# One cross-attention and feed-forward layer on eight cores: the calls of four engines in another order

## The chip, the cores and the metric

The kernel runs on the 8 cores of one Trainium2 chip. Each core takes 8 of the 64 sequences and all weights, and the cores exchange nothing. The time is that of the slowest core in device microseconds (us). Each core has five engines with an instruction stream of their own: TensorE (PE) for matmuls and transposes, the vector engine (DVE), the scalar engine (ACT), GpSimd (POOL), and SyncE (SP), which here only starts DMAs. An engine runs its calls strictly in the order in which they are written and waits on semaphores for those of others.

## The reference

For each sequence of 128 tokens and 256 features, with `LN` a layer norm without weights:

```
q = LN(x); k = v = ctx
ig, fg = gates of [q, k, v], 8 heads each                # [8, S]
cs = cumsum(log_sigmoid(fg))
log_D = cs[:, None] - cs[None, :] + ig[None, :], masked to the lower triangle
m = max(log_D, -1);  D = exp(log_D - m)
C = (q k^T / sqrt(32)) * D                               # per head
h = (C / (max(|sum C|, exp(-m)) + 1e-6)) v
x = x + LN(h) * ln_scale
y = LN(x), quantised per token to 8 bits                 # act_quant
h = conv3(y @ ternary(w1)^T) + conv_b                    # depthwise, along the tokens
x = x + quantised(silu(h)) @ ternary(w2)^T
```

The weights are rounded to -1, 0, 1 times their mean magnitude, in the kernel.

## The kernel before

Every engine has one block in the source: definitions of its calls (a call is a small function of some instructions with its waits), then one long hand-written list of calls, and this list is the order. PE has 146 calls, ACT 153, POOL 45, DVE 197. SP's list isn't touched.

The work goes in three stages that overlap.

*Gates (up to some 28 us).* `turn_qk(u)` (PE, L389) transposes a pair of sequences of context or normed x, `copy_qk(u)` (ACT, L760) takes it out of PSUM, `gate(u)` (PE, L403) adds it into the gates. u = 0 to 3 belong to sequences 0 to 3 (first the two context pairs, then the two of x), u = 4 to 7 to sequences 4 to 7. `log_sigmoid(g)` (ACT, L801 to L806) and DVE's `gate_min`, `gate_sums`, `gate_max`, `gate_parts(g)` make the running sums and maxima of a group of four; `spread_parts(g, c)` (DVE, L1298) and SP's key transfers (L336) put them where PE needs them; `floor_logs`, `floor_of`, `turn_floor`, `floor_rows(g)` go from DVE to ACT, PE and DVE and make exp(-m). `spread_heads(i)` (ACT, L793) lays the queries of sequence i out by head in a ring of four buffers. The start also has `clear`, `make_selectors` (DVE), `fill_keys`, `fill_rows` (ACT), `rstd_x` and `copy_vals` (POOL, L1104 and L1115).

*Cells (some 24 to 68 us), sequence i, half c of the heads.* `exponents(i, c)` (PE, L450 to L469) writes log_D to one of two banks, `decays(i, c)` (ACT, L844) takes its exponential, `score(i, c)` (PE, L479) writes q k^T, `weigh(i, c)` (DVE, L1315) multiplies both, `values(i)` (PE, L493) multiplies by v and the ones. DVE then does `row_sum`, `normaliser`, `inverse`, `cell_rows`, `cell_stats`, `cell_moments`, `weigh_cell(i)`, and `finish_cell(i)` (POOL up to sequence 4, then DVE) adds the residual. `values(i + 1)` waits for `cell_rows(i)`, as there is one bank for a cell. Beside this go the weights: `sum_weights` (ACT, L818), `total_weights` (PE), `weight_factors` (DVE), `round_weights(w)` (ACT, L823, 128x2048 each), `cut_weights(w)` (DVE, L1256), `turn_weights(w, k)` (PE, L430) and `copy_weights(w, k)` (ACT, L837). Two buffers for the decays and two banks for them let ACT run at most two sequences ahead.

*Feed-forward (some 52 us to the end).* `mid_stats`, `mid_moments`, `max_mid`, `scale_mid`, `dequantise_mid` (DVE), `rstd_mid`, `low` (POOL), `norm_mid`, `quantise_mid`, `high`, `copy_xt` (ACT) and `turn_ffn_in` (PE) make the quantised input in two half-precision parts. The hidden layer runs in three groups of sequences, (0 to 3), (4, 5), (6, 7), in eight chunks c: `hidden(q, c)` (PE, L527), `middle_tap(q, c)` (ACT, L877), then the two other taps of the convolution, `left_tap` (DVE, L1423) and `right_tap` (DVE, L1430) or `right_part` (ACT) with `add_right` (POOL). `turn_hidden(i, half)` (PE), `silu(i, half)` (ACT, L894), `token_max`, `token_scale` (DVE), `quantise(i)` (POOL), `turn_back(i, half)` (PE, L564), `round_back(i, half)` (ACT, L903), `ffn_out(i)` (PE, L581) and `finish(i)` (DVE, L1461) end it, and SP stores the rows. `keep_warm`, `stream_decay` and `stream` are matmuls whose results nobody reads.

ACT's functions are in two tables: one for exponential and logarithm, loaded at the start (L912), and one for SiLU, loaded with `load_silu()` (L909); copies are in both.

## Time and profile before

| | us |
|---|---|
| median of 2 runs | 117.28 (116.38 to 118.18) |
| the profiled execution, own time | 116.48 |
| its span, slowest core | 114.7 (other cores 113.2 to 114.6) |
| PE busy | 101.9 (89%) |
| ACT busy | 95.7 (83%) |
| DVE busy | 90.2 (79%) |
| POOL busy | 54.1 (47%) |

The span runs from the first to the last instruction on the core; the own time is what the run itself reports. The granted clock of TensorE is 1.00 of full speed in the whole profile. Idle time is the span less the busy time, and of an engine that others wait for it is what an order can win; the rows further down say in which stretch it lies.

### The profile page before, as it was taken

Reading aid. Unit: us, or ns where it says so; the run is one execution under the profiler, and the core shown is the slowest. Engines: PE = TensorE matmul, PEld = TensorE weight load, DVE = VectorE, ACT = ScalarE, POOL = GpSimd, SP = SyncE. Lnnn points to the kernel's source line nnn. Section 1 sums busy time; section 2 is a strip of 40 time slices with the busy share of each in tenths; the row PEclk is TensorE's granted clock in tenths of the full one; section 3 lists DMA queues with packets and bytes.
Section 4 is the critical chain, followed back from the end, with each engine's and each line's share of the span. In section 5 each row is a group of like instructions: output and inputs, shape, how many; then the busy total and the mean of one; then the engine's idle time right before and its main releaser. Section 6 shows DMA issues by size and latency. Waiting matters only on the chain.

```text
span 114.7 us, 2147 instructions; the slowest of 8 cores (113.2 to 114.7 us)
## 1 busy us (share of the span) xinstructions
PE 101.9 (89%) x693; PEld 74.9 (65%) x693; DVE 90.2 (79%) x242; ACT 95.7 (83%) x185; POOL 54.1 (47%) x97
## 2 busy tenths in 40 slices
PE   0995989996999999999999999898878899998990
PEld 0994866744837688458968466266556687997880
DVE  1524941862999988998999899999999999998141
ACT  0895299999999998984999998799999999996540
POOL 7817850000000776976987613566135938440600
DMA  1989997100000000000000000000000000011222
GB/s 15 220 200 324 324 315 125 14 4 3 3 1 3 9 2 0 0 3 0 0 0 6 0 3 0 0 0 0 6 0 0 0 3 0 6 41 50 91 91 97
DMA packets 7187, 5.62 MB, mean 49 GB/s; under 512 B 2680, under 2 KB 6904, under 8 KB 7176
## 3 DMA queue, kind: packets, MB, share of 16 engines
q1 hardware_dynamic: 7072, 5.43, 17.1%
q10 hardware_dynamic: 104, 0.05, 0.5%
q8 instruction: 6, 0.10, 0.4%
q14 instruction: 5, 0.04, 0.1%
HBM read 4.39 MB, written 1.05 MB: 47 GB/s over the span
## 4 chain that ended last, share of the span: by engine, by line
PE 38%; DVE 30%; ACT 12%; DMA 8%; POOL 4%; issue 4%; SPq 0%; DVEq 0%; POOLq 0%
DMA ctx_rows<-in_ctx 8%; ACT q_heads L793 7%; PE score L479 6%; PE bank L564 6%; PE bank L493 6%; DVE hid L1423 6%; PE bank L581 5%; DVE hid L1430 3%; ACT qk L760 3%; DVE mx L1437 3%; DVE cmat L1315 3%; DVE xn L1412 2%; PE hidden L527 2%; PE bank L403 2%; PE bank L547 2%
## 5 line engine op out<-in xcount | busy, mean ns | idle before, releaser
L493 PEld LDWEIGHTS bank<-vals,cmat 128*128 128x128 f32 x128 | 15.3, 192 | 1.2 <-issue 0.5
L1103 POOL TENSOR_SCALAR ve<-mv 128x1 f32<-128x1 f32 (+2 forms) x14 | 3.0, 217 | 27.0 <-DVE mv L1359 24.1
L479 PE MATMUL score<-q_heads,qk 128*128 128x512 f32 x32 | 15.6, 603 | 0.0
L493 PE MATMUL bank<-vals,cmat 128*128 128x33 f32 x128 | 15.2, 273 | 0.0
L793 ACT ACTIVATE q_heads<-qk 32x256 f32<-32x256 f32 x32 | 13.2, 412 | 0.4
L527 PE MATMUL hidden<-xt,w1t 128*128 128x256 f16 (+1 forms) x64 | 11.5, 312 | 1.8 <-DVE hid L1430 1.1
L1158 POOL TENSOR_SCALAR tok<-tok,q 128x1024 f32<-128x1024 f32 x8 | 8.9, 1122 | 8.4 <-DVE q L1448 8.4
L1315 DVE SCALAR_TENSOR_TENSOR cmat<-score,decay 128x512 f32<-128x512 f32 x16 | 10.8, 683 | 2.1 <-ACT decay L844 1.8
L1104 POOL TENSOR_TENSOR rs<-ve,half_neg 128x1 f32<-128x1 f32 (+2 forms) x14 | 11.7, 834 | 1.2
L1153 POOL TENSOR_TENSOR hid<-hid,right 128x254 f32<-128x254 f32 (+1 forms) x9 | 7.2, 804 | 10.0 <-DVE hid L1423 10.0
L903 ACT ACTIVATE hq<-bank 128x512 f16<-128x512 f32 x16 | 9.3, 612 | 3.1 <-PE bank L564 3.0
L527 PEld LDWEIGHTS hidden<-xt,w1t 128*128 128x128 f16 x64 | 5.6, 97 | 7.3 <-DVE hid L1423 2.7
L877 ACT ACTIVATE hid<-hidden,conv_bias,tap 128x256 f32<-128x256 f32 (+1 forms) x16 | 10.0, 651 | 0.4 <-PE hidden L527 0.2
L1437 DVE TENSOR_REDUCE mx<-tok 128x2 f32<-128x1024 f32 x8 | 9.7, 1211 | 0.5 <-ACT tok L894 0.5
L564 PE MATMUL bank<-ident_f,tok 128*128 128x128 f32 x64 | 9.0, 274 | 0.4 <-ACT hq L903 0.3
L1423 DVE SCALAR_TENSOR_TENSOR hid<-hidden,tap,hid 128x254 f32<-128x254 f32 (+1 forms) x16 | 9.0, 570 | 0.0
L479 PEld LDWEIGHTS score<-q_heads,qk 128*128 128x128 f32 x32 | 5.4, 190 | 4.4 <-issue 4.0
L351 PE MATMUL bank<-ident_f 128*128 128x128 f32 x28 | 5.6, 391 | 2.9 <-POOL ident_h L1079 2.9
L564 PEld LDWEIGHTS bank<-ident_f,tok 128*128 128x128 f32 x64 | 7.2, 141 | 1.1 <-issue 0.7
L351 PEld LDWEIGHTS bank<-ident_f 128*128 128x128 f32 x28 | 5.4, 301 | 2.9 <-POOL ident_h L1079 2.9
L1143 POOL TENSOR_TENSOR halves<-xn,halves 128x256 f16<-128x256 f32 x8 | 5.7, 732 | 2.0 <-ACT halves L860 1.9
L581 PE MATMUL bank<-w2t,hq 128*128 128x256 f16 x48 | 6.1, 272 | 0.1
(154 smaller groups left out, 258.5 us busy)
## 6 DMA issues: line engine op xcount, KB each, us to landing
x_in<-in_x SPq DMA_DIRECT2D x2, 512.0 KB, 8.5
ctx_rows<-in_ctx SPq DMA_DIRECT2D x2, 512.0 KB, 9.9
hid<-in_w SPq DMA_DIRECT2D x1, 1024.0 KB, 15.0
hid<-in_w SPq DMA_DIRECT2D x2, 512.0 KB, 13.0
out<-mid SPq DMA_DIRECT2D x2, 256.0 KB, 2.1
out<-mid SPq DMA_DIRECT2D x4, 128.0 KB, 2.1
keys<-parts SPq DMA_DIRECT2D x18, 2.0 KB
ln_row<-in_ln_scale SPq DMA_DIRECT2D x1, 128.0 KB, 8.5
```

The lines of the kernel that those rows point to most:

```text
L351: pe.matmul(to, ident_f[:], ident_f[:], start=True, stop=True)
L479: pe.matmul(b_score[:, c, :], qk[:, i, KC + c, :], q_heads[:, i % RING, c].rearrange("p r s -> p (r s)"), start=True, stop=True).then_inc( ...
L493: mm = pe.matmul(b_cell[:, CELL * h:CELL * (h + 1)], cmat[:, i % 2, h // HALF, h % HALF, :], vals[:, i, h, :], start=True, stop=True)
L527: mm = pe.matmul(chunk_bank(q, c), w1t[:, k % KC, c * P:(c + 1) * P], xt[:, g, k, at], start=k == 0, stop=k == 2 * KC - 1)
L564: mm = pe.transpose(back_bank[half][:, k * P:(k + 1) * P], tok[:, n % SEQS, c * P:(c + 1) * P], ident_f[:])
L581: mm = pe.matmul(out_bank[n], hq[:, c, i * S:(i + 1) * S], w2t[:, c, :], start=c == 0 and not second, stop=c == HC - 1 and not first)
L793: ins = act.activation(q_heads[rows, i % RING, :, r, :], qk[rows, i, 0:KC, :], ACT.Copy)
L877: act.activation(chunk(q, c), chunk_bank(q, c), ACT.Identity, bias=conv_bias[:, c:c + 1], scale=tap[:, c, 1:2]).then_inc(mid_tap, 1)
L1104: return pool.tensor_tensor(rs[:, lo:lo + n], ve[:, lo:lo + n], half_neg[:, 0:n], ALU.pow)
L1315: dve.scalar_tensor_tensor(out=cmat[:, i % 2, c], in0=b_score[:, c, :].rearrange("p (r s) -> p r s", r=HALF), scalar=DH ** -0.5, in1=decay ...
L1423: dve.scalar_tensor_tensor(out=t[:, :, 1:], in0=h[:, :, :S - 1], scalar=tap[:, c, 0:1], in1=t[:, :, 1:], op0=ALU.mult, op1=ALU.add).then_i ...
L1437: dve.tensor_reduce(mx4[:, g, at:at + 2, half], tok[:, at:at + 2, half * HID // 2:(half + 1) * HID // 2], AX.X, ALU.max, apply_absolute_va ...
```

## The change

Nothing is computed in another way, and no buffer, wait or DMA changes: the four lists hold the same calls in another order. SP's list and the first loads of ACT (the gate weights and biases, then the exponential's table) stay first. `load_silu()` stood two copies behind the last exponential, `decays(7, 1)`, and stands now five chunks later, behind `middle_tap(0, 4)`. On ACT the `spread_heads` calls come later and the first decays earlier, and the weights' sums and roundings earlier. The diff, cut to its start on each engine; what is left out are further swaps, mostly of neighbours, in the hidden stage:

```diff
@@ -590,101 +590,101 @@
             gate(1)
             turn_qk(2)
             turn_qk(3)
+            gate(2)
+            gate(3)
             turn_qk(4)
-            gate(2)
+            score(0, 0)
             turn_qk(5)
-            gate(3)
-            turn_qk(6)
-            score(0, 0)
             score(0, 1)
             gate(4)
+            turn_qk(6)
+            gate(5)
             turn_qk(7)
-            gate(5)
             gate(6)
             exponents(0, 0)
             exponents(0, 1)
-            turn_floor(0)
             gate(7)
             exponents(1, 0)
             exponents(1, 1)
             values(0)
             score(1, 0)
+            turn_floor(0)
             score(1, 1)
             exponents(2, 0)
+            score(2, 0)
             exponents(2, 1)
-            score(2, 0)
             score(2, 1)
             exponents(3, 0)
             values(1)
+            total_weights()
+            turn_floor(1)
+            score(3, 0)
+            values(2)
             exponents(3, 1)
-            score(3, 0)
             score(3, 1)
-            values(2)
             exponents(4, 0)
+            values(3)
+            score(4, 0)
             exponents(4, 1)
-            total_weights()
-            values(3)
             exponents(5, 0)
+            score(4, 1)
+            turn_weights(0, 0)
+            turn_weights(0, 1)
             exponents(5, 1)
-            score(4, 0)
-            score(4, 1)
-            turn_floor(1)
-            exponents(6, 0)
-            turn_weights(0, 0)
             score(5, 0)
-            score(5, 1)
-            turn_weights(0, 1)
             values(4)
             turn_weights(0, 2)
+            score(5, 1)
+            exponents(6, 0)
             turn_weights(0, 3)
+            values(5)
+            turn_weights(1, 0)
+            turn_weights(1, 1)
             score(6, 0)
-            turn_weights(1, 0)
-            values(5)
-            turn_weights(1, 1)
+            exponents(6, 1)
             turn_weights(1, 2)
-            exponents(6, 1)
+            score(6, 1)
             turn_weights(1, 3)
-            score(6, 1)
+            turn_ffn_in(0)
             exponents(7, 0)
-            turn_ffn_in(0)
+            score(7, 0)
             turn_ffn_in(1)
-            exponents(7, 1)
             values(6)
             turn_ffn_in(2)
+            exponents(7, 1)
             turn_ffn_in(3)
-            score(7, 0)
             score(7, 1)
             hidden(0, 0)
             hidden(0, 1)
+            values(7)
             hidden(0, 2)
-            values(7)
             hidden(0, 3)
             hidden(0, 4)
             stream_decay(4)
             turn_ffn_in(4)
             hidden(0, 5)
+            turn_ffn_in(5)
             hidden(0, 6)
...
@@ -911,117 +911,117 @@
             load_gates()
             act.preload_act_table_set("natural_log_exp_and_others")
             clear_heads()
+            fill_rows()
             fill_keys()
-            fill_rows()
             place_gate_weights()
             copy_qk(0)
             copy_qk(1)
             copy_qk(2)
+            copy_qk(3)
             spread_heads(0)
-            copy_qk(3)
+            log_sigmoid(0)
             copy_qk(4)
+            copy_qk(5)
+            sum_weights(0)
+            copy_qk(6)
             spread_heads(1)
-            log_sigmoid(0)
-            copy_qk(5)
-            copy_qk(6)
-            spread_heads(2)
             copy_qk(7)
-            spread_heads(3)
-            floor_of(0)
-            spread_heads(4)
             decays(0, 0)
             decays(0, 1)
             log_sigmoid(1)
+            floor_of(0)
+            spread_heads(2)
             decays(1, 0)
             decays(1, 1)
-            sum_weights(0)
             sum_weights(1)
             sum_weights(2)
             decays(2, 0)
             decays(2, 1)
+            floor_of(1)
+            spread_heads(3)
+            decays(3, 0)
+            spread_heads(4)
+            round_weights(0)
+            decays(3, 1)
+            round_weights(1)
+            decays(4, 0)
             spread_heads(5)
-            decays(3, 0)
+            decays(4, 1)
+            decays(5, 0)
             spread_heads(6)
-            decays(3, 1)
-            floor_of(1)
+            copy_weights(0, 0)
+            copy_weights(0, 1)
+            decays(5, 1)
             spread_heads(7)
-            decays(4, 0)
-            decays(4, 1)
-            round_weights(0)
-            decays(5, 0)
-            decays(5, 1)
-            round_weights(1)
-            copy_weights(0, 0)
+            copy_weights(0, 2)
+            norm_mid(0)
             decays(6, 0)
-            norm_mid(0)
             norm_mid(1)
-            copy_weights(0, 1)
-            copy_weights(0, 2)
             copy_weights(0, 3)
-            quantise_mid(0)
-            quantise_mid(1)
-            copy_weights(1, 0)
-            high(0)
-            high(1)
             norm_mid(2)
             norm_mid(3)
+            copy_weights(1, 0)
+            quantise_mid(0)
             copy_weights(1, 1)
+            quantise_mid(1)
+            high(0)
             copy_weights(1, 2)
+            high(1)
             decays(6, 1)
             copy_weights(1, 3)
             quantise_mid(2)
             quantise_mid(3)
-            decays(7, 0)
+            copy_xt(0)
             high(2)
             high(3)
-            copy_xt(0)
+            decays(7, 0)
             copy_xt(1)
-            decays(7, 1)
             copy_xt(2)
             copy_xt(3)
-            load_silu()
+            decays(7, 1)
             norm_mid(4)
             norm_mid(5)
             middle_tap(0, 0)
             middle_tap(0, 1)
-            middle_tap(0, 2)
             right_part(0, 1)
             quantise_mid(4)
             quantise_mid(5)
+            high(4)
+            middle_tap(0, 2)
+            high(5)
             middle_tap(0, 3)
-            high(4)
             right_part(0, 3)
-            high(5)
             middle_tap(0, 4)
-            copy_xt(4)
+            load_silu()
             middle_tap(0, 5)
             right_part(0, 5)
+            copy_xt(4)
             middle_tap(0, 6)
             copy_xt(5)
             silu(0, 0)
             middle_tap(0, 7)
...
@@ -1163,30 +1163,30 @@
             more_constants()
             gate_weights()
             rstd_x(0)
+            rstd_x(1)
             copy_vals(0)
+            finish_cell(0)
             copy_vals(1)
-            rstd_x(1)
-            finish_cell(0)
             finish_cell(1)
             finish_cell(2)
+            finish_cell(3)
             rstd_mid(0)
-            finish_cell(3)
             rstd_mid(1)
+            finish_cell(4)
             low(0)
             low(1)
-            finish_cell(4)
             rstd_cell(5)
...
@@ -1461,165 +1461,165 @@
                 dve.scalar_tensor_tensor(out=mid[:, n, :], in0=out_bank[n], scalar=out4[:, n:n + 1], in1=mid[:, n, :],
                                          op0=ALU.mult, op1=ALU.add).then_inc(result, 1)
 
+            make_selectors()
             clear()
-            make_selectors()
             stats_x(0)
             norm_x(0)
             norm_x(1)
             norm_x(2)
             norm_x(3)
             stats_x(1)
+            gate_min(0)
             norm_x(4)
             norm_x(5)
             norm_x(6)
-            norm_x(7)
-            gate_min(0)
             gate_sums(0)
             gate_max(0)
+            norm_x(7)
             gate_parts(0)
-            floor_logs(0)
             spread_parts(0, 0)
             spread_parts(0, 1)
-            floor_rows(0)
             weigh(0, 0)
             weigh(0, 1)
+            floor_logs(0)
             gate_min(1)
             gate_sums(1)
             gate_max(1)
             gate_parts(1)
+            floor_rows(0)
             row_sum(0)
             weigh(1, 0)
+            spread_parts(1, 0)
             normaliser(0)
             weigh(1, 1)
             inverse(0)
-            spread_parts(1, 0)
             cell_rows(0)
+            spread_parts(1, 1)
+            cell_stats(0)
+            floor_logs(1)
+            cell_moments(0)
+            weigh_cell(0)
             weigh(2, 0)
             weigh(2, 1)
-            cell_stats(0)
-            spread_parts(1, 1)
-            cell_moments(0)
-            floor_logs(1)
-            weigh_cell(0)
             row_sum(1)
             normaliser(1)
             inverse(1)
             cell_rows(1)
+            weight_factors()
+            weigh(3, 0)
             cell_stats(1)
-            weigh(3, 0)
             cell_moments(1)
-            weigh(3, 1)
             weigh_cell(1)
-            mid_stats(0)
             row_sum(2)
...
```

## Rows read from the trace of the kernel before

**Rows 1.** Busy time by stage: stretch, length, then each engine's us.

```profile
0.00:28.00 28.00, 21.71 (x139) 17.18 (x139) 13.34 (x42) 20.75 (x40) 11.11 (x30) 1.00 0.61 158
28.00:66.00 38.00, 37.60 (x227) 25.66 (x228) 35.58 (x105) 34.59 (x66) 21.86 (x40) 1.00 0.01 2
66.00:101.00 35.00, 32.03 (x239) 22.95 (x238) 34.62 (x82) 33.60 (x69) 18.18 (x26) 1.00 0.01 1
```

**Rows 2.** ACT timeline, 19 to 28: start, us, instruction.

```profile
19.37 0.36 ACT L801 ACTIVATE softp<-bank,gate_bias 32x128 f32<-32x128 f32 x1
...
25.67 1.68 ACT L793 ACTIVATE q_heads<-qk 32x256 f32<-32x256 f32 x4
27.37 0.60 ACT L844 ACTIVATE decay<-bank 128x512 f32<-128x512 f32 x1
```

**Rows 3.** DVE timeline, 14 to 46.

```profile
14.18 0.38 DVE L1235 BATCH_NORM_AGGREGATE mv<-st 128x2 f32<-128x6 f32 x4
16.02 1.38 DVE L1241 TENSOR_SCALAR xn<-x_in,mv,rs 128x256 f32<-128x256 f32 x4 [1.47 <-POOL rs L1104]
...
28.07 1.29 DVE L1315 SCALAR_TENSOR_TENSOR cmat<-score,decay 128x512 f32<-128x512 f32 x2 [1.78 <-ACT decay L844]
...
33.54 0.15 DVE L1335 SCALAR_TENSOR_TENSOR norm<-rowabs,floor_t 128x8 f32<-128x8 f32 x1
...
38.02 0.16 DVE L1327 TENSOR_REDUCE rowabs<-bank 128x8 f32<-128x8 f32 x1
...
45.08 0.49 DVE L1335 SCALAR_TENSOR_TENSOR norm<-rowabs,floor_t 128x8 f32<-128x8 f32 x1
```

**Rows 4.** PE timeline, 24 to 67.

```profile
24.02 0.39 PE L450 MATMUL bank<-mask,ident_b 128*128 128x512 bf16 x1
...
42.87 1.97 PE L493 MATMUL bank<-vals,cmat 128*128 128x33 f32 x16
...
65.33 1.89 PE L527 MATMUL hidden<-xt,w1t 128*128 128x512 f16 x8
```

**Rows 5.** ACT timeline: the weights' sums and the first rounding.

```profile
30.52 1.91 ACT L818 ACTIVATE tok<-hid 128x2048 f32<-128x2048 f32 x1
...
32.41 1.06 ACT L818 ACTIVATE tok<-hid 128x1024 f32<-128x1024 f32 x1
...
43.58 2.00 ACT L823 ACTIVATE hid<-hid,w_scale 128x2048 f32<-128x2048 f32 x1 [0.30 <-DVE w_scale L1248]
```

**Rows 6.** DMA issues: size, us to landing.

```profile
hid<-in_w SPq DMA_DIRECT2D x1, 1024.0 KB, 15.0
```

**Rows 7.** Timeline of SP's DMA issues.

```profile
3.41 1.67 SPq L323 DMA_DIRECT2D hid<-in_w  x1
...
23.47 18.24 SPq L336 DMA_DIRECT2D keys<-parts  x18
```

**Rows 8.** ACT timeline, 64 to 104.

```profile
64.37 1.28 ACT L909 ACT_TABLE_LOAD   x1
...
65.77 1.08 ACT L849 ACTIVATE xn<-mid,off,rs 128x256 f32<-128x256 f32 x2
66.76 1.42 ACT L877 ACTIVATE hid<-hidden,conv_bias,tap 128x512 f32<-128x512 f32 x2
...
85.09 0.60 ACT L877 ACTIVATE hid<-hidden,conv_bias,tap 128x256 f32<-128x256 f32 x1
...
103.02 0.62 ACT L894 ACTIVATE tok<-bank 128x512 f32<-128x512 f32 x1
```

**Rows 9.** Busy time by stretch, ACT alone.

```profile
66.76:101.00 34.24, 32.84 (x68) 1.00 0.01 1
...
48.40:66.76 18.36, 15.76 (x34) 1.00 0.00 1
```

**Rows 10.** GpSimd timeline: the second value copy, one multiply.

```profile
13.17 1.43 POOL L1115 COPY vals<-ctx_rows 128x256 f32<-128x256 f32 x4 [0.49 <-DMA ctx_rows<-in_ctx]
...
44.94 0.61 POOL L1124 TENSOR_TENSOR hcell<-hcell,rs 128x256 f32<-128x256 f32 x1
```

More of the change, by code:

```diff
@@ L672, in _ @@
             turn_hidden(2, 0)
+            turn_hidden(3, 0)
             stream(2)
             hidden(1, 1)
-            turn_hidden(3, 0)
             stream(2)
             hidden(1, 2)
-            hidden(1, 3)
             turn_hidden(0, 1)
             turn_hidden(1, 1)
+            hidden(1, 3)
             stream(1)
@@ L696, in _ @@
             turn_hidden(5, 0)
+            hidden(2, 2)
             turn_back(1, 0)
             turn_back(1, 1)
-            hidden(2, 2)
             hidden(2, 3)
@@ L707, in _ @@
             turn_hidden(6, 0)
-            turn_back(2, 0)
+            hidden(2, 7)
             turn_hidden(7, 0)
-            hidden(2, 7)
             turn_back(2, 1)
@@ L1002, in _ @@
             middle_tap(0, 7)
[L1003 removed]
             silu(1, 0)
             silu(2, 0)
[L1006 to L1008 removed]
+            middle_tap(1, 0)
             norm_mid(6)
             norm_mid(7)
+            middle_tap(1, 1)
+            right_part(1, 1)
+            silu(3, 0)
             middle_tap(1, 2)
[L1012 removed]
             silu(0, 1)
[L1014 to L1015 removed]
             quantise_mid(6)
             quantise_mid(7)
+            middle_tap(1, 3)
+            silu(1, 1)
+            right_part(1, 3)
             middle_tap(1, 4)
@@ L1518, in _ @@
             cell_stats(2)
-            weight_factors()
+            weigh(3, 1)
             cell_moments(2)
-            mid_stats(1)
-            weigh_cell(2)
-            mid_moments(0)
+            cut_weights(0)
             row_sum(3)
             normaliser(3)
+            weigh_cell(2)
             inverse(3)
@@ L1528, in _ @@
             cell_stats(3)
-            cut_weights(0)
+            cell_moments(3)
             weigh(4, 0)
-            mid_stats(2)
-            weigh(4, 1)
-            cell_moments(3)
-            floor_rows(1)
-            weigh_cell(3)
-            weigh(5, 0)
-            cut_weights(1)
-            weigh(5, 1)
-            max_mid(0)
+            weigh_cell(3)
+            mid_stats(0)
+            mid_stats(1)
+            weigh(4, 1)
+            mid_moments(0)
+            weigh(5, 0)
+            floor_rows(1)
+            mid_stats(2)
             mid_stats(3)
             row_sum(4)
-            scale_mid(0, 0)
             mid_moments(1)
-            scale_mid(0, 1)
             normaliser(4)
@@ L1547, in _ @@
             cell_rows(4)
+            weigh(5, 1)
             cell_stats(4)
+            cell_moments(4)
+            cut_weights(1)
+            max_mid(0)
+            row_sum(5)
+            scale_mid(0, 0)
+            weigh_cell(4)
+            scale_mid(0, 1)
+            normaliser(5)
+            max_mid(1)
             dequantise_mid(0)
-            cell_moments(4)
+            inverse(5)
+            cell_rows(5)
+            scale_mid(1, 0)
             dequantise_mid(1)
             weigh(6, 0)
-            weigh_cell(4)
-            row_sum(5)
-            normaliser(5)
-            inverse(5)
-            max_mid(1)
-            cell_rows(5)
-            scale_mid(1, 0)
             cell_stats(5)
+            cell_moments(5)
             scale_mid(1, 1)
-            cell_moments(5)
+            mid_stats(4)
             weigh_cell(5)
@@ L1570, in _ @@
             mid_moments(2)
+            weigh(7, 0)
             row_sum(6)
```

97 lines of the change are left out of this document (44 added, 53 removed).

## The prediction, made before the run

> **What bounds the kernel now.** I read the busy times by stage first [rows 1]. Up to 28 us no engine is full: the vector engine (DVE) works 13.34 of 28 us. From 28 to 66 us DVE works 35.58 of 38 us and the scalar engine (ACT) 34.59; from 66 to 101 us they work 34.62 and 33.60 of 35 us; TensorE (PE) is nearly as busy, partly with filler matmuls. After 101 us comes a tail that the diff hardly touches. Calls that are only put in another order can't shorten such full stretches by more than their idle time. So the gain, if any, is a head start before 28 us, and the question is how much of it is still there when the last SiLU is written.
>
> Next come the start's timelines [rows 2, 3]. DVE's first weighing of scores (`weigh`) starts at 28.07, after 1.78 us of waiting for ACT's first decay, which starts only at 27.37 although PE wrote the exponents from 24.02 on [rows 4]. Between stand ACT's `spread_heads(2)` to `(4)`, 1.7 us each [rows 2]. Before that, the gates of the first four sequences wait for ACT's log-sigmoid at 19.37.
>
> **The change, step by step.** I lay the new order over these durations, each call starting when its engine and its inputs are free. All sums are against the profiled execution (span 114.7, own time 116.48 us, near the lower of the two runs shown, 116.38; the median of 117.28 lies 0.8 above it).
>
> *Start: 3.0 us ahead.* ACT now copies `copy_qk(3)` before it spreads, and PE does `gate(2)`, `gate(3)` right behind `turn_qk(3)`. The two copies end at 15.3, the spread at 17.0 and the gates at about 16.9, so the log-sigmoid starts at 17.05: 2.3 us earlier. DVE gives 0.7 of that back, as `norm_x(4)` to `(6)` (1.38 / 4 = 0.35 each [rows 3]) now stand between `gate_min(0)` and `gate_sums(0)`; its second spreading of parts ends at 23.35. ACT now does only `sum_weights(0)` (2.0 [rows 5]), `spread_heads(1)` and two copies before the first decay, which starts when PE has its exponents, at 24.45; the first `weigh` starts at 25.05 for 28.07. `sum_weights(0)` needs w1, whose landing the profile puts 15.0 us after its issue at 3.41 [rows 6, 7]; if that counts from the issue's end, 0.6 us is lost here.
>
> *To the second cell's row sum: 1.8 ahead.* ACT has only postponed work. DVE's waits here are new: for the second log-sigmoid, which starts only when PE ends `gate(7)` at 26.1 (0.6 in two pieces), and for `turn_floor(0)`, which PE now does behind `score(1, 0)`, at 30.2 (0.3). The rest, 0.3, is ACT's `sum_weights(1)`, `(2)` (1.05 each [rows 5]) before `decays(2, 0)`, which ends at 32.8. `row_sum(1)` starts at 36.2 for 38.02 [rows 3].
>
> *Middle: 1.1 ahead.* `round_weights(0)` (1.9) [rows 5] now stands in front of `decays(3, 1)`, which ends at 41.05; DVE idles 0.35 and `values(3)` starts at 41.75 for 42.87 [rows 4]. `round_weights(1)` (41.05 to 43.0) stands in front of `decays(4, 0)`, but DVE has cell 3 and `cut_weights(0)` to do. Cells 4 and 5 are now run ahead of other work. DVE waits 0.5 before `weigh(5, 0)` (its score is behind two weight turns and an exponent on PE) and 0.35 before `row_sum(4)`; at the last scores PE and DVE wait for ACT, which by then has caught up with its postponed spreads. `hidden(0, 0)` starts at 64.2 for 65.33, and ACT's first middle tap at 65.45 for 66.76 [rows 4, 8].
>
> *The table change.* From its start to the next call ACT spends 65.77 - 64.37 = 1.40 us, 1.28 of it the load [rows 8]. Before, it stands after the last decay and its two copies; now it stands after `middle_tap(0, 4)`, among the taps. It was between the last exponential and the first SiLU before too, so this part of the change's name only moves it. The stretch of ACT from 66.76 to 101.00 has 1.40 us of idle [rows 9], so the 1.4 us that it adds there has no cover but the 1.31 us by which ACT arrives earlier, and whatever of the idle it fills. By the steps, `middle_tap(1, 4)` starts at 84.1 for 85.09 [rows 8]. DVE stands about 1.6 ahead there, since `dequantise_mid(4)`, `(5)` no longer wait for each other's scale; ACT is the later of the two.
>
> A rule against this step: the load's row shows no idle before it, and the next call comes 0.12 us after its end, with the dummy SiLU between [rows 8], so I price 1.40 in all. The Trainium skill, "ScalarE: Activation LUTs", section "What ACT_TABLE_LOAD costs", adds a drain of about 1.38 us to each change, 2.66 in all. By that, an estimate from this page, the load among the taps would leave 1.3 us less, and the forecast would be no change; the trace agrees with the load's 1283 ns and shows no drain.
>
> *End: 1.0 ahead.* From 85 us on the order differs by swaps of neighbours, one slot of 0.4 to 0.6 us each, on three engines that are 96 to 99% busy. I price them at nothing, bounded by 0.6 lost (one slot on ACT) and 0.9 won (what then is left of ACT's idle of 1.40). The tail stays, and the last SiLU starts near 102.0 for 103.02 [rows 8].
>
> *Edits at nothing.* `make_selectors` before `clear` and `fill_rows` before `fill_keys`: all four end before 9.4 and the gate weights come at 9.71; without that cover 0.35. On GpSimd, `rstd_x(1)` ahead of `copy_vals(0)` starts at 14.69 either way, since DVE's statistics end at 14.56 [rows 3]; the copies are done at 17.6 and wanted at 27.4. `copy_vals(1)`, 1.43 us [rows 10], now stands between `finish_cell(0)` and `finish_cell(1)`, 37.0 to 38.4, while the latter waits for DVE until 39.35; uncovered it costs 1.43. SP's key transfers for sequences 4 to 7 start 2.7 us earlier, behind `gate_parts(1)`; all 18 took 18.24 us with the wait in it [rows 7], so three are out about 2 us after it, and `exponents(4, 0)` comes 10 us after it.
>
> DVE can also be held by GpSimd: `normaliser(3)` took 0.49 us beside GpSimd's multiply, for 0.15 at 33.54 [rows 3, 10], 0.3 each. The moved `copy_vals(1)` could hold DVE up to four times, 0 to 1.3 us; I take 0, as what DVE then runs mostly reads PSUM. The Trainium skill, "SBUF — State Buffer", section "Who interferes with whom", says that a DVE instruction with two SBUF inputs and a GpSimd one that reads SBUF exclude each other; that fits the two rows, and would spare the PSUM readers.
>
> **Sum:** +3.0 - 1.2 - 0.2 - 0.5 (1.1 at `hidden(0, 0)`) + 0.2 (ACT's first tap) - 0.3 (table load less idle filled) = 1.0 us. 116.5 - 1.0 = 115.5.
>
> **Rivals.**
> *The head start lasts.* ACT's idle of 18.36 - 15.76 = 2.6 us from 48.4 to 66.76, and 1.40 after it [rows 9], is filled wholly, and DVE keeps the 2 to 3 us. For it: a joint order fits the waits that I only followed call by call. Against: postponed spreads eat just this idle. It gives 116.5 - 2.9 = 113.6.
> *Nothing is left.* DVE's holds by GpSimd (0.3 each) and hops between engines, which I took short, eat the 1.0 us; so would a table change that takes longer among the taps than in its old place. It gives 116.4.
> *ACT becomes the bound.* If both roundings (3.9 us) hold `decays(3, 1)` and `(4, 0)` with DVE waiting, the 3.0 are gone and 0.9 lost, and the table load's 1.4 comes among the taps uncovered: 116.5 + 2.3 = 118.8. It decides if ACT ends `decays(3, 1)` over 2 us after its score, where I have 0.6. For it: ACT has only 3.4 us of idle in the 38 from 28 to 66 [rows 1], 2.6 of it after 48.4 [rows 9]. Against: cells 2 and 3 give DVE work at that place.
> *The words do nothing*: the first loads and the table change stood there before; that is inside "nothing is left".
>
> **Chances.** My forecast (115.5, its own range 114.6 to 116.1) 0.46; nothing left 0.22; head start lasts 0.20; ACT the bound 0.12. Faster by over 2% (about what a measurement of this kernel tells from no change; 2.3 us) is the third case: 0.20; slower by over 2% is the last: 0.12; within 2%: 0.68. The range runs from the middle of the third case, 113.6, up to 117.6, halfway between nothing and the last case, with what an execution near the upper one shown would add.
>
> **What would show it.** First `decay` near 24.5 and first `weigh` near 25.1 (right start); `row_sum(1)` near 36.2; DVE's idle of 0.3 to 0.5 at `weigh(3, 1)` and `weigh(5, 0)`, released by ACT and PE; first middle tap near 65.5; the load at 71.8 with DVE not idle behind it; last SiLU ending near 102.6. I am wrong low if ACT idles over 1 us between 28 and 48, or DVE over 1.5 us in the middle; wrong high if ACT's idle from 48 to 101 is under 2 us.

## The result, and the profile after

The new order took 113.53 us (median of 11 runs, 112.98 to 114.90) for 117.18 (10 runs of the kernel before): a ratio of 0.971 with a 95% interval of 0.967 to 0.975, so 2.9% faster where 0.9% was forecast (115.5 for 116.5). The profiled execution took 113.79 us with a span of 112.0, for 116.48 and 114.7 before: 2.7 us less. That is the time of the rival "the head start lasts", 113.6.

The windows by stage of the kernel after come first; the columns are those of [rows 1].

```profile
0.00:28.00 28.00, 23.68 (x152) 19.00 (x153) 14.89 (x47) 20.05 (x36) 9.53 (x26) 1.00 0.62 158
28.00:48.40 20.40, 20.35 (x115) 13.77 (x115) 18.91 (x57) 19.20 (x36) 11.69 (x22) 1.00 0.02 3
48.40:66.00 17.60, 17.18 (x114) 11.93 (x116) 16.38 (x50) 16.77 (x36) 11.36 (x23) 1.00 0.00 1
66.00:101.00 35.00, 32.14 (x250) 24.08 (x251) 34.29 (x83) 34.85 (x73) 18.70 (x25) 1.00 0.02 8
```

In the last row ACT works 34.85 of 35 us; before it was 33.60 in the same stretch [rows 1]. In each of the three stages of [rows 1] PE, DVE, ACT and GpSimd together work more than before, and the end is nearer. From 48.4 to 101 us ACT idles for 0.83 + 0.15 = 0.98 us: the prediction's own sign of a time below its forecast was less than 2. Where the milestones lie now, DVE's timeline first (start, duration, engine, line, operation, idle before it and its releaser):

```profile
24.99 1.33 DVE L1315 SCALAR_TENSOR_TENSOR cmat<-score,decay 128x512 f32<-128x512 f32 x2 [2.17 <-ACT decay L844]
...
35.97 0.17 DVE L1327 TENSOR_REDUCE rowabs<-bank 128x8 f32<-128x8 f32 x1
36.16 0.45 DVE L1335 SCALAR_TENSOR_TENSOR norm<-rowabs,floor_t 128x8 f32<-128x8 f32 x1
...
40.86 0.69 DVE L1315 SCALAR_TENSOR_TENSOR cmat<-score,decay 128x512 f32<-128x512 f32 x1
...
64.39 0.68 DVE L1315 SCALAR_TENSOR_TENSOR cmat<-score,decay 128x512 f32<-128x512 f32 x1
```

The last row is `weigh(7, 1)`. In the kernel before it was:

```profile
65.53 0.69 DVE L1315 SCALAR_TENSOR_TENSOR cmat<-score,decay 128x512 f32<-128x512 f32 x1
```

PE's timeline of the kernel after:

```profile
40.91 1.87 PE L493 MATMUL bank<-vals,cmat 128*128 128x33 f32 x16
...
63.37 1.89 PE L527 MATMUL hidden<-xt,w1t 128*128 128x512 f16 x8
```

and ACT's:

```profile
64.83 1.43 ACT L877 ACTIVATE hid<-hidden,conv_bias,tap 128x512 f32<-128x512 f32 x2
...
70.38 0.78 ACT L877 ACTIVATE hid<-hidden,conv_bias,tap 128x512 f32<-128x512 f32 x1
71.18 1.28 ACT L909 ACT_TABLE_LOAD   x1
72.47 0.20 ACT L909 ACTIVATE act_scratch<-half_neg 128x1 f32<-128x1 f32 x1
72.58 0.76 ACT L877 ACTIVATE hid<-score,conv_bias,tap 128x512 f32<-128x512 f32 x1
...
83.26 0.68 ACT L877 ACTIVATE hid<-hidden,conv_bias,tap 128x256 f32<-128x256 f32 x1
...
99.69 0.60 ACT L894 ACTIVATE tok<-score 128x512 f32<-128x512 f32 x1
100.17 0.62 ACT L894 ACTIVATE tok<-bank 128x512 f32<-128x512 f32 x1
```

| start of (us) | before | forecast | after |
|---|---|---|---|
| first `weigh` | 28.07 | 25.05 | 24.99 |
| `row_sum(1)` | 38.02 | 36.2 | 35.97 |
| `values(3)` | 42.87 | 41.75 | 40.91 |
| `hidden(0, 0)` | 65.33 | 64.2 | 63.37 |
| first middle tap | 66.76 | 65.45 | 64.83 |
| `middle_tap(1, 4)` | 85.09 | 84.1 | 83.26 |
| last SiLU | 103.02 | 102.0 | 100.17 |

The two traces are of different cores, and within one execution the first `weigh` of the eight cores differs by 1.45 us before (26.62 to 28.07) and by 1.25 after (23.74 to 24.99). Counted from that call to the last SiLU, 74.95 us passed before and 75.18 after. So of the 3.08 us of head start 2.85 reach the end, but not untouched. From the first `weigh` to the last one (`weigh(7, 1)`, at 65.53 before and 64.39 after) the new order takes 39.40 us for 37.46: 1.94 are given back. The prediction named no time for this call; it left 1.1 us of head start at `hidden(0, 0)`, where 1.96 were left. From `weigh(7, 1)` to the last SiLU the new order takes 35.78 us for 37.49, and wins 1.71. Most of that second part was not in my sum.

ACT's busy time in four consecutive stretches of the hidden stage shows where it is won. Before:

```profile
66.76:76.80 10.04, 9.13 (x18) 1.00 0.00 1
76.80:85.09 8.29, 8.10 (x18) 1.00 0.01 2
85.09:94.72 9.63, 9.33 (x22) 1.00 0.00 1
94.72:103.02 8.30, 8.08 (x19) 1.00 0.02 7
```

and after (first middle tap, `middle_tap(1, 4)` and last SiLU are the first, third and last bounds in both):

```profile
64.83:75.44 10.61, 10.46 (x20) 1.00 0.00 1
75.44:83.26 7.82, 7.82 (x18) 1.00 0.01 2
83.26:93.39 10.13, 10.13 (x25) 1.00 0.00 1
93.39:100.17 6.78, 6.78 (x15) 1.00 0.01 2
```

ACT had 36.26 us with 34.64 busy and no table load; it has 35.34 with 35.19 busy, the load's 1.40 among them. Idle fell from 1.62 to 0.15. But the busy time of the same calls also fell, by 34.64 - (35.19 - 1.40) = 0.85 us. The last two rows of ACT's timeline above show a way in which that can happen: a call of 0.60 us whose successor starts 0.48 us after it. Where a call's inputs are ready in time it starts before the record of the last one ends; where they are late, that 0.12 is lost, and no idle time is shown for it. The Trainium skill, "ScalarE: Activation LUTs", section "What ACT_TABLE_LOAD costs", puts this overlap at about 93 ns; the trace agrees in kind, with 0.12 us.

### The profile page after: what moved, and what is told of

It is laid out like the page before. It is cut to its first block, busy times and chain, and to the rows that moved or that the text cites. A ratio compares the mean times of both kernels' runs of the same rounds, so it can differ in the third digit from the quotient of the medians.

```text
span 112.0 us, 2142 instructions; the slowest of 8 cores (110.1 to 112.0 us)
## 1 busy us (share of the span) xinstructions
PE 101.1 (90%) x688; PEld 75.3 (67%) x693; DVE 88.8 (79%) x242; ACT 95.0 (85%) x185; POOL 53.5 (48%) x97
## 4 chain that ended last, share of the span: by engine, by line
PE 35%; DVE 27%; ACT 17%; DMA 8%; issue 7%; POOL 2%; SPq 0%; DVEq 0%; POOLq 0%; ACTq 0%
DMA ctx_rows<-in_ctx 8%; PE bank L564 6%; DVE hid L1423 6%; ACT q_heads L793 6%; PE bank L581 5%; PE hidden L403 4%; PE bank L403 3%; ACT decay L844 3%; DVE hid L1430 3%; DVE mx L1437 3%; DVE cmat L1315 3%; PE bank L389 2%; PE score L479 2%; DVE xn L1412 2%; PE hidden L527 2%
## 5 line engine op out<-in xcount | busy, mean ns | idle before, releaser
L1103 POOL TENSOR_SCALAR ve<-mv 128x1 f32<-128x1 f32 (+2 forms) x14 | 5.3, 382 | 28.2 <-DVE mv L1359 18.5
L479 PE MATMUL score<-q_heads,qk 128*128 128x512 f32 x32 | 16.9, 608 | 0.0
L903 ACT ACTIVATE hq<-bank 128x512 f16<-128x512 f32 x16 | 9.9, 680 | 3.0 <-PE bank L564 3.0
L877 ACT ACTIVATE hid<-hidden,conv_bias,tap 128x256 f32<-128x256 f32 (+1 forms) x16 | 11.6, 729 | 0.0
L1104 POOL TENSOR_TENSOR rs<-ve,half_neg 128x1 f32<-128x1 f32 (+2 forms) x14 | 9.8, 702 | 1.2
L527 PE MATMUL score<-xt,w1t 128*128 128x256 f16 (+1 forms) x32 | 5.6, 299 | 0.9 <-ACT xt L865 0.7
```

What stands on the lines that cost most here:

```text
L479: pe.matmul(b_score[:, c, :], qk[:, i, KC + c, :], q_heads[:, i % RING, c].rearrange("p r s -> p (r s)"), start=True, stop=True).then_inc( ...
L527: mm = pe.matmul(chunk_bank(q, c), w1t[:, k % KC, c * P:(c + 1) * P], xt[:, g, k, at], start=k == 0, stop=k == 2 * KC - 1)
L877: act.activation(chunk(q, c), chunk_bank(q, c), ACT.Identity, bias=conv_bias[:, c:c + 1], scale=tap[:, c, 1:2]).then_inc(mid_tap, 1)
L903: act.activation(hq[:, half * HC // 2:(half + 1) * HC // 2, i * S:(i + 1) * S], back_bank[half][:].rearrange("p (c s) -> p c s", c=HC // 2 ...
```

## Experiments

All edits are to the new order unless said otherwise; ratios are to the kernel before on the same chip. The stretches are read from cores at full granted clock, between the same calls in each kernel.

| kernel | ratio | first `weigh` to `weigh(7, 1)` | to first middle tap | to last SiLU |
|---|---|---|---|---|
| before | 1 | 37.46 | 1.23 | 36.26 |
| new order | 0.971 | 39.40 | 0.44 | 35.34 |
| early part new | 1.002 | 39.40 | 1.73 | 36.58 |
| the same, load moved | 0.996 | 39.39 | 0.43 | 37.03 |
| late part new | 0.991 | 37.46 | 0.87 | 35.64 |
| old order, load moved | 1.011 | 37.47 | 0.86 | 37.00 |
| new, load in old place | 0.987 | 38.89 | 1.80 | 35.16 |
| new, last part old | 0.977 | 39.40 | 0.43 | 35.86 |
| new, one more ACT call | 0.984 | 39.38 | 0.44 | 36.36 |
| new, spreads on GpSimd | 0.963 | 38.05 | 0.50 | 35.34 |

Some cores of the new order reach `weigh(7, 1)` after 38.7 to 38.9 us and not 39.4, and take 35.7 to 35.8 us from there to the last SiLU like the others. Differences of 0.5 in that column alone say nothing.

**The new order up to the hidden stage, and the old one after it.** Start, cells and all calls up to the last decay are new; from the first `hidden` on every engine has its old list. Cut on ACT:

```diff
             decays(7, 1)
+            load_silu()
             norm_mid(4)
...
             middle_tap(0, 4)
-            load_silu()
             middle_tap(0, 5)
```

> All four lists in the new order up to the start of the hidden stage (PE up to score(7, 1), the scalar engine up to decays(7, 1), the vector engine up to finish_cell(6), GpSimd up to rstd_cell(6)), then in the old order. Theory A: the change wins in two places, some 1.9 us before the first middle tap (64.83 for 66.76 in the two traces) and some 1.0 us after middle_tap(1, 4), where the scalar engine now has no idle. This kernel then keeps the first part alone: about 1.9 us under before, ratio about 0.984. Rival B: the late win is only the head start felt later, and the late order is neutral: ratio about 0.971 as for the whole change.

Measured: 116.34 us, ratio 1.002 [0.999, 1.004]. ACT's timeline of a core at full clock:

```profile
63.43 1.28 ACT L909 ACT_TABLE_LOAD   x1
...
65.82 1.43 ACT L877 ACTIVATE hid<-hidden,conv_bias,tap 128x512 f32<-128x512 f32 x2
...
100.95 0.60 ACT L894 ACTIVATE tok<-bank 128x512 f32<-128x512 f32 x1 [0.21 <-PE bank L564]
...
102.40 0.62 ACT L894 ACTIVATE tok<-bank 128x512 f32<-128x512 f32 x1
```

The first `weigh` of this core starts at 24.69, so its head start is 3.4 us, and the last SiLU stands at 102.40 for 103.02. The head start by itself wins nothing that can be measured: 1.9 us go before `weigh(7, 1)`, as in the new order, and with the old hidden stage another 0.8 behind it (1.73 + 36.58 us for 1.23 + 36.26). So "the head start lasts", the rival that gave the measured time, doesn't hold of the head start alone.

**The other half: old up to there, new after it.**

> The other half: the old order up to the hidden stage, then the new one, the SiLU table among the taps. Theory A: the late order alone wins 0.5 to 1.0 us, ratio 0.991 to 0.996, and the two halves add up to the whole. Rival B: the late order is neutral, ratio 1.00. Rival C: without the head start the table load among the taps has no cover, 1.4 us less what idle it fills: ratio 1.00 to 1.01.

115.18 us, ratio 0.991 [0.989, 0.994]: 1.0 us, as the table's row has it (36.51 from `weigh(7, 1)` to the last SiLU for 37.49). No gain and 0.9% do not add up to 2.9%: two thirds of the gain need both halves. The early part postpones ACT's work and pays for it before `weigh(7, 1)`; the late part then starts its taps 0.44 us behind that call, with the table load out of the way.

**The table load alone**, three ways. New order, load back behind the last decay:

```diff
             decays(7, 1)
+            load_silu()
...
             middle_tap(0, 4)
-            load_silu()
```

> The new order with load_silu moved back, directly behind decays(7, 1). Theory A: the scalar engine has no idle from 64.8 us on, so its 1.4 us cost the same at either place, less the 0.1 us that it waits at 63.7: within 0.3 us of the new order, ratio to before 0.970 to 0.974. Rival D: the new place of the table change is what wins, since the first middle taps come 1.4 us earlier to the vector engine: 1.0 to 1.4 us slower than the new order, ratio 0.98. In the trace the load's row and the call behind it show whether a drain is paid at this place.

114.80 us, 0.987 [0.982, 0.992]: worse than the new order, 36.96 us from `weigh(7, 1)` to the last SiLU for 35.78 on cores at full clock. These 1.2 us are the order's; two cores of the profiled execution had their clock at 0.5 for 3.4 us from some 68 us on, one of them the slowest (113.3 us), so part of the measured time is the clock's. Two lines of the waits of its core 0 that the new order's list lacks (engine, line waited for, us in total, times, longest):

```profile
DVE mx L1396 <- ACT xn L849: 1.2, 1, 1.2
ACT hid L877 <- PE score L527: 0.8, 1, 0.8
```

DVE waits 1.2 us for ACT's `norm_mid(4)`, which stands behind the load there, and ACT later 0.8 for PE: I read it so that the load no longer stands between calls that others don't need yet.

The old order with the load moved behind `middle_tap(0, 4)`:

> The old order with load_silu alone moved to its new place, behind middle_tap(0, 4). Theory D: the place of the table change wins, because the first taps reach the vector engine 1.4 us earlier and it then has work while the load runs: the last SiLU comes 0.7 to 1.0 us earlier after the first weigh than the old order's 74.96 us, and this one move makes the -0.9% of the late half; ratio 0.991 to 0.994. Rival A: the late half's win is that of the other swaps; the load alone is neutral, 0.999 to 1.003.

117.53 us, 1.011 [1.005, 1.018], slower than with the load in its old place. Of these 1.2 us only 0.37 lie between the first `weigh` and the last SiLU (75.33 us for 74.95 on cores at full clock). Some 0.9 lie outside the cores' spans: own time less longest span is 2.5 to 2.8 us in its four executions, and 1.8 in the kernel before. What the time outside the spans is no trace shows. And the early half with the load moved:

> New order up to the hidden stage and the old one behind it, with load_silu alone moved to its new place. The same kernel without this move took 77.71 us from the first weigh to the last SiLU, the whole new order 75.18. Theory D: the place of the load is at least half of these 2.5 us: 76.0 to 76.4, ratio 0.980 to 0.986. Rival A: the other swaps of the hidden stage are most of it: 77.3 or more, ratio 0.995 or more.

115.83 us, 0.996 [0.993, 0.998]; in six of its ten executions too 2.4 us or more lie outside the longest span, so by the stretches it is nearer to the new order than by its time. With the old list of the hidden stage the moved load costs 0.37 us more than it saves (old start) or wins 0.85 of its 1.40 us (new start). The step from this kernel to the new order is the other moves of the hidden stage alone, mostly swaps of neighbours, and it takes the last stretch from 37.03 to 35.34: 1.7 us. With the load in its old place the same moves are worth 36.58 - 35.16 = 1.4.

**Which swaps.** New up to `middle_tap(1, 4)`, old from there on all engines:

> The new order up to middle_tap(1, 4) (PE up to hidden(1, 4), the vector engine up to left_tap(1, 4), GpSimd up to add_right(1, 3)), then the old one. I had priced the swaps behind this point at nothing. Theory H: they are worth 1.0 us, since every kernel so far with the old order there took 17.92 us from middle_tap(1, 4) to the last SiLU and every one with the new order 16.8 to 16.95: so +1.0 us, ratio to before 0.980 to 0.983. Rival B: the stretch is short only because calls arrive earlier: 0 to 0.3 us, 0.972 to 0.975.

113.83 us, 0.977 [0.969, 0.984]. From `middle_tap(1, 4)` to the last SiLU 17.41 us for 16.91 in the new order: half a microsecond of the 1.7 lies there, the rest before. The new order gains 1.02 us over the order before in this stretch (17.93); the other half of that comes from the order ahead of it, though the calls it speeds up stand here. That is between the two expectations, 1.0 and at most 0.3.

**Is ACT alone the bound of the hidden stage?** One more ACT call behind `middle_tap(1, 4)`, an in-place copy of a decay tile that is no longer used:

```diff
             middle_tap(1, 4)
+            extra()   # activation(decay[:, 0], decay[:, 0], Copy), 128x1024
             silu(2, 1)
```

> The new order with one more call on the scalar engine behind middle_tap(1, 4): a copy of 128x1024 in place in a buffer that nobody reads any more, 1.06 us alone and some 0.95 us between neighbours. Theory N: the scalar engine sets the pace of the whole hidden stage, as it has no idle there, so the last SiLU and the end come later by nearly all of it: +0.8 to +1.0 us, ratio to before 0.979 to 0.981. Rival O: the vector engine and the scalar engine share the bound, and half or more is absorbed: +0.5 us or less, 0.972 to 0.976.

114.58 us, 0.984 [0.980, 0.988]. ACT's timeline there:

```profile
82.95 0.67 ACT L877 ACTIVATE hid<-hidden,conv_bias,tap 128x256 f32<-128x256 f32 x1
83.40 1.17 ACT L909 ACTIVATE decay<-decay 128x1024 f32<-128x1024 f32 x1
84.35 0.71 ACT L894 ACTIVATE tok<-score 128x512 f32<-128x512 f32 x1
```

The call holds ACT for 84.35 - 83.40 = 0.95 us, and `middle_tap(1, 4)` to last SiLU becomes 17.94 for 16.91. About one to one: from this place on nothing absorbs more work of ACT, though in the new order DVE is busy for 16.57 of the 16.91 us too. The measured ratio is higher than the 0.979 to 0.981 expected, with an interval that reaches 0.980. One place was tried; and that more work on ACT costs its full length doesn't show that less would win as much, as the run with `high` on GpSimd further down shows.

**The misread wait.** `values(i)` waits for each half of its cell's weights when it comes to it, not for both at its start as I had it. Made to wait for both:

```diff
+                pe.wait_ge(cmat_ready, 2 * i + 2)
                 for h in range(HEADS):
-                    if h % HALF == 0:
-                        pe.wait_ge(cmat_ready, 2 * i + h // HALF + 1)
```

> The new order, but values(i) waits for both halves of the weighed scores before its first matmul, as my steps had it. Theory A: this is the step that I got wrong; values(3) then starts behind weigh(3, 1), near 41.6 instead of 40.9, and likewise at the other cells where the second half comes late: 0.8 us slower than the new order, ratio to before about 0.978. Rival E: the slack further on takes it up: same as the new order, 0.971.

114.88 us, 0.989 [0.985, 0.993]. On cores at full clock `row_sum(3)` comes 0.86 us later after the first `weigh`, and the last SiLU after 74.94 to 75.06 us, which lies between the two times that the new order shows (next run); their spans are 110.6 to 111.1 us. One core (112.7) had its granted clock at 0.5 for 3.4 us from 43.4 on, and that core is the time. So the misread 0.85 us is hardly felt at the end; the measured loss is the clock's, and the runs behind the next one show more of that.

**The new order once more**, beside the runs of its call: 

> The new order itself, beside the others on one chip. All theories: ratio 0.971. From the first weigh to the last SiLU 75.18 us as before it, on every core whose clock stays at 1.0.

 113.08 us, 0.972 [0.967, 0.978]. The time came as expected, the stretch only in part: three of the eight cores took 75.18 or 75.19 us from the first `weigh` to the last SiLU, and five took 74.56 to 74.69, all with a clock of 1.0 up to 110 us. In the first profile of the new order it was five and three. The difference arises before `weigh(7, 1)`; its cause stays open.

**`spread_heads(2)` in front of the first decay again.**

```diff
             copy_qk(7)
+            spread_heads(2)
             decays(0, 0)
...
             floor_of(0)
-            spread_heads(2)
```

> The new order with one of the postponed calls back in front of the first decay on the scalar engine: spread_heads(2), 1.7 us. The first weigh comes 1.1 to 1.7 us later. Theory F: the head start at the first weigh is what reaches the end, since from there on every engine is full: last SiLU later by nearly as much, 1.0 to 1.5 us, ratio to before 0.98 to 0.984. Rival G: the scalar engine has the same work either way and fills its own idle, so that it comes back: 0 to 0.4 us, ratio 0.971 to 0.975.

118.98 us, 1.023 [1.019, 1.028]: 6 us slower than the new order by one call's place. The spans and clocks of two of its cores, and windows of core 3, then one of core 4:

```profile
core 3: 117.4 us, clock 0.940
core 4: 111.1 us, clock 1.000
```

```profile
38.00:42.00 4.00, 4.00 (x17) 2.90 (x17) 3.08 (x9) 3.32 (x4) 2.45 (x5) 0.56 0.02 5
...
44.00:48.00 4.00, 4.00 (x16) 3.25 (x16) 1.72 (x6) 1.73 (x5) 1.47 (x3) 0.50 0.00 0
```

```profile
44.00:48.00 4.00, 4.00 (x24) 2.80 (x22) 3.56 (x10) 3.88 (x10) 3.43 (x8) 1.00 0.01 2
```

The same program on the same input: core 4 does 24 matmuls in those 4 us and core 3 does 16 at the lower level, with DVE and ACT at 1.7 of 4 us behind it. Two cores kept the clock (111.1 and 112.2), two had it halved for 3.4 us, two for 6.8 and two for 13.7 (117.0 and 117.4). The first `weigh` comes 1.1 us later than in the new order (25.3 for 24.2, medians of eight cores). The two cores at full clock then take 74.46 us to the last SiLU, for 74.56 to 75.19 there. So as an order it loses 0.4 to 1.0 us, and two cores are too few to choose between the two expectations; as a kernel it is slower than before.

**The same with PE kept busy.** Two more mask matmuls ahead of the exponents of cells 1 to 4, their sum thrown away:

```diff
+                if 1 <= i <= 4:
+                    for k in range(2):
+                        pe.matmul(dec_bank[c], ident_b[:], mask..., start=True, stop=True)
```

> The kernel with spread_heads(2) back in front of the first decay, with two more matmuls of the mask (0.22 us each, overwritten by the next) at the head of exponents(i, c) for i = 1 to 4, 3.5 us of TensorE work in all. Theory L: the loss of e10 (ratio 1.023, 118.98 us) is the clock of TensorE, which fell to half at 38 us on six cores for 3.4 to 13.7 us; with TensorE busier in that stretch it stays up, and the time falls to that of e10's undisturbed core plus at most 1 us: 113.5 to 115 us, ratio 0.975 to 0.988. Rival M: the order itself loses it, or the extra matmuls cost more than they save: 118 us or more.

116.15 us, 0.998 [0.996, 1.000]. The clock stayed at 0.998 to 1.0 on all eight cores, and the worst of them fell from 117.4 to 114.3 us; the best rose from 111.1 to 113.0, as the filler itself took about 2 us and not the 1 or less expected (76.4 us from the first `weigh` to the last SiLU for 74.46). So the time lies between the two expected ranges: the loss was the clock's, as theory L had it, at a higher price for the cure. The fall hangs on what PE does, and not on the call's place as such; and filler in a full stretch isn't free.

**Off ACT, onto GpSimd.** If ACT is the bound, taking work from it should win more than any order. Four of the eight `spread_heads`, (2) to (5), on GpSimd between `copy_vals(0)` and `finish_cell(0)` (the diff is cut: ACT's four calls go, and `score` waits for the new semaphore):

```diff
+            def pool_spread(i):
+                ...
+                for r in range(HALF):
+                    rows = slice(DH * r, DH * (r + 1))
+                    pool.tensor_copy(q_heads[rows, i % RING, :, r, :], qk[rows, i, 0:KC, :]).then_inc(q_pool, 1)
+                    pool.wait_ge(q_pool, HALF * (i - 2) + r + 1)
...
             copy_vals(0)
+            pool_spread(2)
+            ...
+            pool_spread(5)
             finish_cell(0)
```

> The new order with spread_heads(2) to (5), 6.7 us of scalar engine work, done by GpSimd in its idle stretch from 17.5 to 34 us, each copy waiting for the one before. Theory I: the scalar engine then no longer delays decays and roundings between 27 and 46 us, and of the 1.94 us that the new order loses from the first weigh to the last (39.40 for 37.46) at least half comes back: ratio 0.955 to 0.965. Rival K: GpSimd's reads of SBUF hold the vector engine's two-input instructions in the gates, or TensorE's waits there let its clock fall: not faster, 0.972 or more.

112.25 us, 0.963 [0.955, 0.970], with all spans of the profiled execution between 109.3 and 110.4 us: the fastest of the study. But one of its four executions took 119.58 us, with one core at 117.6 and a mean clock of 0.941, and the others at 109.3 to 110.4. So this kernel isn't safe from the fall of the clock either, and how often it comes four executions can't tell. GpSimd's timeline and the window 28 to 48.4:

```profile
18.10 6.60 POOL L1121 COPY q_heads<-qk 32x256 f32<-32x256 f32 x12 [0.16 <-ACT qk L764]
31.22 1.90 POOL L1121 COPY q_heads<-qk 32x256 f32<-32x256 f32 x4 [6.52 <-PE score L483]
```

```profile
28.00:48.40 20.40, 20.40 (x116) 13.85 (x115) 18.92 (x57) 13.52 (x23) 13.75 (x26) 1.00 0.01 3
```

A copy takes GpSimd 0.55 us, one by one, where it had been waiting for DVE. ACT's busy time there falls from 19.20 to 13.52 us and `weigh(7, 1)` comes 1.35 us sooner after the first, but only that: DVE stays at 18.92 of 20.40 us, so I read it as the engine that now sets the pace ahead of the hidden stage. PE, whose row shows 20.40 of 20.40, is not excluded; no run varied either.

The eight `high(i)` copies (0.40 us each) on GpSimd, in the middle and the hidden stage:

> The new order with the eight high(i) copies (0.31 to 0.41 us each) moved from the scalar engine to GpSimd, right before each low(i). Theory I: the scalar engine has no idle from the first middle tap to the last SiLU (35.19 of 35.34 us), so the four copies in that stretch give back 0.6 to 1.2 us until the vector engine (34.9 of 35.3) is the bound: ratio 0.962 to 0.967. Rival J: the vector engine is as full, and the two steps in a row on GpSimd delay the transposes: 0 or slower, 0.972 to 0.978.

115.67 us, 0.990 [0.980, 1.000], slower than the new order. At full clock the last SiLU comes 76.5 us after the first `weigh`. Here GpSimd follows ACT and precedes PE, and ACT now waits for turned halves (`xt`), 2.6 us in the whole kernel and 1.1 of them in the hidden stage. Both together:

> Both moves to GpSimd together. Theory I: the gains add, as they lie in different stretches: ratio 0.945 to 0.960, and it beats both kernels. Rivals J and K: no better than the better one of the two alone.

0.977 [0.968, 0.987]. Two of the four executions took 113.83 and 113.96 us; the other two, 116.39 and 119.91, had one core each at a mean clock of 0.970 and 0.942. So both moves together are slower than the first alone, and the gains don't add. What moves must have time to spare at both ends, and `high(i)` hasn't.

## Why the prediction missed

- **Start: right.** 24.99 for 25.05, by ACT's first decay at 24.28 for 24.45, and DVE's wait of 2.17 us released by it. Inside, the first log-sigmoid started at 16.57 for 17.05; the second waited for PE's gates until 25.95, laid at 26.1.
- **To the second row sum: right within 0.23** (35.97 for 36.2). The moved `copy_vals(1)` held DVE by nothing that its rows show, as priced. The one long row of DVE here, `norm` at 36.16 (0.45 us for 0.17), stands beside GpSimd's add of `finish_cell(0)` and not beside the copies:

```profile
35.87 0.72 POOL L1125 TENSOR_TENSOR mid<-hcell,x_in 128x256 f32<-128x256 f32 x1
36.54 1.44 POOL L1115 COPY vals<-ctx_rows 128x256 f32<-128x256 f32 x4
```

- **Middle: 0.8 too late in the sum.** `values(3)` was put at 41.75 and came at 40.91, for I took its two half waits for one, and DVE's wait of 0.35 us at `weigh(3, 1)` didn't come; those before `weigh(5, 0)` and `row_sum(4)` did, 0.41 for 0.5 and 0.26 for 0.35. `hidden(0, 0)` came at 63.37 for 64.2, so 1.96 of the head start were left there and not 1.1. The half waits are not the reason, as the run with the whole wait shows: its slack takes them up. Which wait ahead of `hidden(0, 0)` I laid too long stays open.
- **First middle tap: 0.6 too late in the sum.** It came at 64.83 for 65.45, by the 0.83 of `hidden(0, 0)`; it stands 1.46 us behind that call, where I had 1.25.
- **The table change: the price right, the cover too small.** 1.40 us from the load's start to the next tap, as in the old place, and no drain behind it. But the term -0.3 took the cover for ACT's shown idle. Taps to `middle_tap(1, 4)` took 18.43 us with the load in them, for 18.33 before without it and 18.65 forecast: 0.2 of the miss.
- **"End": this step failed.** I priced the late swaps of neighbours at nothing and bounded their gain by 0.9, "what then is left of ACT's idle". All moves of the hidden stage but that of the load are worth 1.4 to 1.7 us together (0.5 of it in the last part), and the last SiLU came 1.0 us nearer to `middle_tap(1, 4)` (16.91 for 17.93). Two things were wrong: such moves sit in the whole hidden stage and not only behind 85 us, and the bound by idle time leaves out that the same calls can take less busy time, 0.85 us over this stage. That this comes from overlap where inputs are ready is my reading of the rows.

The first tap, the taps to `middle_tap(1, 4)` and the end make up the miss at the last SiLU: 0.6 + 0.2 + 1.0 = 1.8 of 102.0 - 100.17. The rival "the head start lasts" was right in its time and that nearly all of ACT's idle would be filled (0.98 us were left from 48.4 to 101); its reason, as its name puts it, holds only with the new hidden stage. "ACT becomes the bound" failed its own test: `decays(3, 1)` ended at 40.78, 0.15 us behind the end of its score at 40.63, and not over 2. More work of ACT does cost its full length behind `middle_tap(1, 4)`, but the order fed ACT better there. "Nothing is left" was near for the early part alone, at 1.002.

What stays open besides is which single swap ahead of `middle_tap(1, 4)` wins how much; I tried them only together. Whether overlap or filled idle is the cause of each swap's gain was read from the busy times and not varied by itself.

## What to carry to other kernels

On an engine that a profile shows 96% busy, the idle time isn't the ceiling of what an order can win there: compare the starts of neighbouring calls where inputs are ready with those where they aren't. Judge the parts of a joint order together, since a head start in front of an unchanged full stretch was worth nothing here and the same with its late part 2.9%. Then look for an engine with time to spare at both ends: four spreads on GpSimd won another 1% in three of four executions.

## What the runs showed of the hardware

- TensorE's granted clock fell from 1.0 to 0.5 (2.4 to 1.2 GHz) on single cores of one execution, for 3.4, 6.8 or 13.7 us, while others with the same program kept it. In the run with `spread_heads(2)` in front it fell between 38.0 and 38.9 us on six cores, in each of four executions on some, and with filler there in none of ten. PE has a short wait ahead of it, but that alone doesn't decide. In the windows (PE's busy time is the first number behind the length) core 3, whose clock fell, and core 4, which kept it, come first, then the new order, then the order before, which waits longer and kept the clock:

```profile
30.00:34.00 4.00, 3.75 (x14) 1.45 (x12) 3.92 (x13) 1.49 (x4) 0.00 (x0) 1.00 0.02 4
30.00:34.00 4.00, 3.75 (x16) 1.66 (x14) 3.85 (x13) 1.38 (x3) 0.04 (x1) 1.00 0.02 5
30.00:34.00 4.00, 4.00 (x13) 1.83 (x14) 3.80 (x13) 3.17 (x6) 0.00 (x0) 1.00 0.02 4
26.00:30.00 4.00, 3.06 (x22) 2.19 (x21) 1.99 (x5) 3.83 (x10) 0.00 (x0) 1.00 0.01 2
```

  As the slowest core sets the time, one call's place cost 6 us. The profiles of the order before and of the new one show no such fall ahead of the tail, but single executions without a profile have a core at a mean clock of 0.983 to 0.985 too: one of the new order (114.90 us), and one to two among 7 to 19 of the order before (117.74 to 118.74 us). In the new order with the load in its old place it fell on core 2 at 68 us, after PE had been busy for 3.20 of 4 us, and core 0 kept it after 2.85. What decides between two cores with the same schedule no run shows.
- The time from the first `weigh` to the last SiLU repeats to within 0.05 us from core to core in the order before (74.94 to 74.98), while its start differs by 1.45 us. In the new order it falls in two groups, 75.18 to 75.19 and 74.50 to 74.69. So counting from such a call makes single traces comparable to a tenth of a microsecond only where such groups are told apart.
